# Where the attention weights are divided by their sums: GpSimd or VectorE

## What was changed

The multiplication by the reciprocals leaves GpSimd's program and comes into VectorE's, behind the four reciprocals of the same step and before its next low parts. GpSimd has nothing to do in these blocks then, but for clearing a few rooms at their start. The function is shared by L2 and L3.

```diff
--- before.py
+++ after.py
@@ -3030,6 +3030,10 @@
             total = m.stat[i % 8][1]
             v.wait_ge(at("exponentials", i))
             v.e.reciprocal(total, total).then_inc(*v.did("totals"))
+        for r in range(RAW_R):
+            p, total = m.p[(RAW_R * s + r) % 8], m.stat[(RAW_R * s + r) % 8][1]
+            v.wait_ge(at("totals", RAW_R * s + r))
+            v.e.tensor_scalar(p, p, total, None, ALU.mult).then_inc(*v.did("weights_divided"))
 
     def keys(s):
         k = m.keys[s % 2]
@@ -3083,10 +3087,6 @@
     for room in rooms + [v.low[:, m.last] for v in m.values]:
         g.wait_ge(g.last())
         g.e.memset(room.bitcast(F32), 0.0).then_inc(*g.did("rooms_cleared"))
-    for i in range(RAW_R * NB):
-        p, total = m.p[i % 8], m.stat[i % 8][1]
-        g.wait_ge(c.at("totals", i))
-        g.e.tensor_scalar(p, p, total, None, ALU.mult).then_inc(*g.did("weights_divided"))
     leave_pool(c)
```

## The program it belongs to

```python
q = heads(x @ Wq)
k = heads(context @ Wk)
v = heads(context @ Wv)
scores = jnp.einsum('bhid,bhjd->bhij', q, k) * scale
attn = jax.nn.softmax(scores, axis=-1)
out = jnp.einsum('bhij,bhjd->bhid', attn, v)
out = out.transpose(0, 2, 1, 3).reshape(x.shape[0], x.shape[1], INNER)
return out @ Wo + bo
```

## Baseline

| what | value |
|---|---|
| median of 3 runs | 3122.63 us (3120.43 to 3124.44) |
| profiled execution | 3124.58 us, span 3123.3 us |
| busy TensorE / VectorE / ScalarE / GpSimd | 2588.6 / 1775.8 / 1043.0 / 516.3 us |
| first and last division, both blocks | 1877.9 us and 2737.1 us |
| L2 stretch 2080:2150, busy TensorE / VectorE / ScalarE / GpSimd of 70 us | 65.93 / 44.57 / 36.33 / 21.16 us, 24 divisions |
| L3 stretch 2560:2620, the same of 60 us | 51.62 / 42.10 / 33.59 / 19.44 us, 22 divisions |
| granted TensorE clock in those two stretches | 1.00 and 1.00 |

### Profiler output for the unedited kernel

One profiled execution on the slowest core, in us unless ns is written; L12 is line 12 of the kernel. 1 busy time (PEld: TensorE's weight loads), 2 busy tenths in 40 slices (PEclk: granted clock), 3 DMA queues, 4 the chain that ended last, 5 costly groups with the idle time before them and its releaser, 6 DMA issues.

```text
span 3123.3 us, 45859 instructions
## 1 busy us (share of the span) xinstructions
PE 2588.6 (83%) x18381; PEld 1885.0 (60%) x18381; DVE 1775.8 (57%) x4202; ACT 1043.0 (33%) x2389; POOL 516.3 (17%) x532
## 2 busy tenths in 40 slices
PE   6899898899999788886459959999965898987783
PEld 3666556544488687563348857888733777744542
DVE  5555433476401686648611136766567777769656
ACT  2333310132210233223311115555441566524344
POOL 3222200000121100002020023223201333311000
PEclk8999898899999777987669979999976999988686
DMA  3100000222210231000086721111002112100000
GB/s 120 27 24 25 28 6 1 93 68 71 73 59 21 90 108 62 1 2 1 22 310 250 259 81 54 47 47 54 29 0 103 54 62 62 47 31 3 3 0 14
DMA packets 46964, 188.15 MB, mean 60 GB/s; under 512 B 6400, under 2 KB 20512, under 8 KB 42144
## 3 DMA queue, kind: packets, MB, share of 16 engines
q1 hardware_dynamic: 45216, 181.03, 17.0%
q0 software_dynamic: 1536, 4.20, 0.4%
HBM read 174.94 MB, written 9.18 MB: 59 GB/s over the span
## 4 chain that ended last, share of the span: by engine, by line
PE 67%; DVE 18%; ACT 7%; issue 5%; POOL 2%; DMA 1%; DVEq 0%; SPq 0%; POOLq 0%; ACTq 0%
PE bank L521 54%; PE bank L2962 2%; PE bank L531 1%; ACT weights L2991 1%; PE bank L661 1%; PE bank L979 1%; PE bank L2043 1%; PE bank L1297 1%; PE bank L4019 1%; DVE stats L598 1%; ACT L_xattn_scratch L1028 1%; DVE L_xattn_parts L3348 1%; PE bank L3281 1%; DVE L_xattn_scratch L1986 1%; DVE L_attn_scratch L2521 1%
## 5 line engine op out<-in xcount | busy, mean ns | idle before, releaser
L521 PE MATMUL bank<-L_xattn_parts 128*128 128x258 f32 (+1 forms) x2304 | 415.7, 335 | 29.0 <-DVE L_xattn_parts L3348 12.8
L521 PEld LDWEIGHTS bank<-L_xattn_parts 128*128 128x128 f32 x2304 | 344.8, 194 | 84.1 <-issue 43.5
L3089 POOL TENSOR_SCALAR weights<-weights,L_xattn_scratch 128x257 f32<-128x257 f32 x256 | 234.5, 935 | 485.6 <-DVE L_xattn_scratch L3032 485.6
L521 PE MATMUL bank<-L_ffn_scratch,weights 128*128 128x512 f32 (+2 forms) x548 | 233.3, 585 | 0.0
L521 PE MATMUL bank<-L_ffn_scratch 128*128 128x128 f32 (+4 forms) x1396 | 211.2, 305 | 11.3 <-DVE L_ffn_scratch L3612 10.7
L521 PEld LDWEIGHTS bank<-L_ffn_scratch 128*128 128x128 f32 (+3 forms) x1396 | 176.8, 184 | 39.2 <-issue 17.3
L2991 ACT ACTIVATE weights<-bank,L_xattn_scratch 128x257 f32<-128x257 f32 x256 | 118.5, 474 | 202.6 <-DVE L_xattn_scratch L3027 202.5
L521 PE MATMUL bank<-weights,L_xattn_scratch 128*128 128x512 f32 (+2 forms) x420 | 173.2, 559 | 13.9 <-DVE L_xattn_scratch L1180 10.7
L521 PEld LDWEIGHTS bank<-L_ffn_scratch,weights 128*128 128x128 f32 (+1 forms) x548 | 103.9, 199 | 128.9 <-issue 128.6
L521 PE MATMUL bank<-L_xattn_scratch 128*128 128x64 f32 (+3 forms) x928 | 160.6, 329 | 24.9 <-ACT L_xattn_scratch L1034 16.6
L521 PE MATMUL bank<-L_ffn_more_parts,L_ffn_parts 128*128 128x512 f32 x768 | 176.5, 392 | 0.0
(11 more groups left out here) (505 smaller groups left out, 4844.1 us busy)
## 6 DMA issues: line engine op xcount, KB each, us to landing
L_ffn_scratch<-in_s_Wgu SPq DMA_DIRECT2D x23, 2144.0 KB, 8.8
L_xattn_scratch<-in_ctx SPq DMA_DIRECT2D x54, 579.0 KB, 3.8
weights<-in_s_eW SPq DMA_DIRECT2D x32, 512.0 KB, 3.8
L_xattn_scratch<-in_ctx_twice SPq DMA_DIRECT2D x22, 579.0 KB, 3.7
XN<-in_s_eW SPq DMA_DIRECT2D x32, 256.0 KB, 2.8
L_xattn_scratch<-in_ctx SPq DMA_DIRECT2D x32, 193.0 KB, 2.4
weights<-in_ctx_twice SPq DMA_DIRECT2D x10, 579.0 KB, 3.7
weights<-in_ctx SPq DMA_DIRECT2D x10, 579.0 KB, 3.8
```

The costliest lines, as they stand in the source:

```text
L521: done = pe.e.matmul(out, lhsT=l, rhs=r, start=first and i == 0, stop=stop and i == n - 1)
L3089: g.e.tensor_scalar(p, p, total, None, ALU.mult).then_inc(*g.did("weights_divided"))
```

## Measured

Change in run time: +1.1%.

The changed kernel took 3155.62 us (median of 4 runs, 3153.55 to 3157.90) against 3123.53 us for the kernel before (4 runs): ratio 1.0107, 95% interval 1.0093 to 1.0122. It is 32.1 us slower; 58 us were forecast. The spans of the two traces are 3123.3 and 3154.0 us.

A forecast was written before the change was run, and what follows sets the result against it. VectorE was to become the bound of undisturbed L3 steps; L3 8 x 1.7 + 24 x 0.9 = 35 us plus L2 8 x 1.7 + 24 x 0.4 = 23 us gave 58 us more: 3180 us, range 3148 to 3212.

The forecast's parts named there:

- GpSimd was not on the path: Both blocks: GpSimd's 0.94 us division has a whole step; TensorE waited 1.3 us for it, so removal saves about 3 us at most.
- VectorE's divisions make it the bound of a plain step: Undisturbed L3 step: VectorE's loop of 8.7 us with divisions exceeds TensorE's 7.7 us, so it grows by about 1.0 us.
- That term, 1.7 us: VectorE, each step: four divisions at 0.43 us each take 1.7 us; 64 steps add 110 us of work.
- VectorE's loop without them: Undisturbed L3 step: copy, keys and values, first maximum, four exponentials and low parts together take 7.0 us on VectorE.
- TensorE's step: Undisturbed L3 step: TensorE needs 3.2 + 3.1 + 1.3 = 7.7 us.
- The step with the turn pays in full: Turn steps, L2 and L3: TensorE already waits for a low part, so the whole 1.7 us is added, 8 times per block.
- The steps with the projection and the finish swallow it: Finishing and projecting steps, mostly in L2: TensorE's work there swallows the added division time.

## Afterwards

### Why the prediction was right in kind and too high in size

The main cause of the 32 us is VectorE. In the plain steps (those with no queries to turn and no tile to finish) its own loop with ScalarE was about as long as TensorE's step, so it had next to no room for the four divisions. Before, the first plain step of a tile in L3 took 7.44 us, and its chain of waits was TensorE's alone (scores 3.1, turning 1.3, products 3.0 us). But VectorE's loop of maximum, exponentials, low parts, copy, keys and values was about 7.4 us long (8.02 us with the divisions, less the 0.63 us that they add), and it waited for TensorE at most some hundredths of a us in it. Only in the second plain step of L3, 7.79 us, did it wait, 0.43 us for TensorE's products. The divisions stretched the way from the last reciprocal to the first low part from 0.49 to 1.12 us. With them every plain step is 8.02 us and its chain of waits has no TensorE in it. When 0.68 us of other work (the keys' low parts) was taken out of this loop and the divisions stayed, the kernel took 3121.52 us beside 3118.88 us for the kernel before, ratio 1.0009 (0.9999 to 1.0019), where the change has 1.0107. Two other kernels fit the same loop: with two of the divisions on VectorE, which occupied it for 0.72 us, it gives 7.70 us for a plain step (7.68 measured), and with four multiplications that nobody reads, 1.39 us, 8.37 us (8.34 measured). About a third of the 32 us has a second cause, TensorE's clock, told below.

- **GpSimd was not on the path: right.** TensorE's matmuls had waited 1.3 us for its divisions in all, and its weight loads 2.0 us. Taking its 235 us of work away gave nothing that shows in the lengths of the steps.
- **VectorE's divisions make it the bound of a plain step: right, the sizes not.** The division was put at 0.43 us, by the normalisation, which has two operations in one instruction (0.47 us); it measured 0.345 us. And four of them were put at four times one; from the start of the first to the start of the next operation they occupy 1.04 us, since the next begins before the last has ended. That term, 1.7 us, was the largest error, and 0.41 us of the 1.04 were free besides. VectorE's loop without them was put at 7.0 us (about 7.4 measured), which made up for some of it. TensorE's step was put at 7.7 us, added up from one step's rows; in the trace the two plain steps of a tile were 7.44 and 7.79 us, so the prediction's figure is one of two. Forecast for a plain L3 step was +0.9 to 1.0 us; measured +0.58 and +0.23 us.
- **The step with the turn pays in full: half right.** 1.7 us was forecast in both blocks. In L2 it paid 0.62 us, the same as the loop (0.63 us), because 0.33 us of the divisions' 1.04 fell into VectorE's former wait for ScalarE's high parts and 0.08 us under the end of the last reciprocal. In L3 it paid 2.15 us, more than the divisions are long, through something the prediction did not name: TensorE's clock.
- **The steps with the projection and the finish swallow it: right in L2** (11.00 and 15.29 us before and after), not in L3, whose finish is shorter and grew by 0.37 us.
- **The clock was the missing term.** TensorE's wait before the turn of L3 grew from 1.76 to 2.38 us in the usual tile. Behind it, in one such tile, the 32 matmuls of the turn took 1.59 instead of 1.17 us and the 14 of the products about 4.6 instead of 3.5 us. The granted clock of turn and products was 0.72 (in one step 0.50) in all seven turn steps of L3, and 1.00 in all seven before. Before, it fell in one of the seven alone, and later, in the scores (0.63); the next plain step was 8.35 instead of 7.44 us then. With nine extra matmuls in the wait the turn steps went from 17.30 to 15.77 us, L3 became 11 us shorter and the kernel's ratio 1.0067 (1.0045 to 1.0089). So 7 x 1.53 = 10.7 us of the 32 are the clock's, a little more with the step of 18.54 us, and about 21 us the loop's. The length of that one wait does not decide it: with the divisions moved behind the low parts of the step the clock fell in four of the seven steps after waits of 1.77 to 2.02 us, and did not in the other three after waits of the same range. What decides in which step it falls stays open.

  The Trainium skill, "TensorE: Matmul & The Clock Gate", section "What's actually happening", says that the gate knows two states, 1.2 and 2.4 GHz, by how busy the array has been. By that rule, the trace agrees in kind: in the changed kernel more waiting came before the fall, and with the wait filled the fall was gone.

In sum: L2 forecast 23 us, measured 10.7; L3 forecast 35, measured 23.5, of which about 11 by the clock. The time that the divisions occupy VectorE was overrated by 60% (1.7 against 1.04 us) and the clock not seen; the two partly cancel. That the time fell into the stated range is in part luck: without the clock's 11 us it would have been near 3145 us, below the range's lower end of 3148.

A theory of the study itself fell too. VectorE's idle time of 60 us before its copies, 1.0 us a step on average, looked like room for the divisions behind the low parts. With them moved there the kernel took 3147.75 us, ratio 1.0094 (1.0067 to 1.0121), and plain steps 8.44 us: nearly all of that idle time lies in other steps, where VectorE waits for TensorE's longer work.

What stays open: why four multiplications of constants, with GpSimd at work beside them, occupied VectorE for 1.39 to 1.60 us and not 1.04 (that kernel had a ratio of 1.0186; GpSimd and the other addresses were not told apart), what decides in which steps TensorE's clock falls, and what moving the keys' low parts would be worth in the kernel before.

### What to carry to other kernels

Before moving work to a second engine that is 70% busy, add up that engine's closed loop in the shortest kind of step and compare it with the step's length; the average idle time says nothing, since it may all lie in the long steps. Where two loops are within a per cent of one another, each addition to either shows at once, and what counts is that something else leaves the loop, as the keys' low parts did here. When TensorE's waits get longer, look at the granted clock of the stretch behind them as well as at the waits themselves.

### What the runs showed of the hardware

- Four 128x257 float32 multiplications by a scalar per partition on VectorE took 0.345 us each by their own duration, but 1.04 us together from first start to the start of the next operation: each starts about 0.09 us before the one ahead has ended.
- With GpSimd dividing at the same time the same instruction took up to 0.555 us (median 0.418), against 0.334 to 0.354 us with GpSimd at rest. One of 0.34 us ran wholly inside a GpSimd division, and the one behind it took 0.54 us; GpSimd's own went from a median of 932 to 954 ns in the kernel with the extra multiplications.
- TensorE's granted clock fell in the middle of a block without any wait of TensorE in L3 over 2.7 us: with waits of 2.38 to 2.65 us before the turn it was 0.72 or 0.50 over turn and products in all seven turn steps, with 1.76 to 2.03 us it was 1.00 there in all seven, and nine matmuls in that wait brought the 1.00 back. With the divisions placed behind the low parts it fell in four of seven such steps after waits of 1.77 to 2.02 us, so the one wait does not settle it.
- The same slow stretch had another price by its place. In turn and products it made the step 1.53 us longer; in the scores, once before the change, the three steps behind it took 27.07 us where 26.19 are usual.
